# Residual work of a binary ResNet block moved between VectorE, ScalarE and TensorE

## The chip, the cores and the metric

The kernel runs on all 8 cores of one Trainium2 chip. Every core runs the same program on its own data and none waits for another. The time is that of the slowest core, in device microseconds (us); each profile shows the slowest core of one execution. TensorE is the matrix engine, VectorE (DVE in the profile) and ScalarE (ACT) work element by element, GpSimd (POOL) does the same more slowly and can't reach PSUM, and SyncE (SP) issues the DMAs.

## What is computed

One residual block with two binarized 3x3 convolutions, on x of shape (32, 256, 28, 28), cut to what matters:

```python
a1 = binary_activation(x, alpha_a1, beta_a1)                  # sign
out = batchnorm(conv3x3(a1, binarize_weight(w1)), g1, b1)
x1 = maxout(out + x, pos1, neg1)                              # pos*relu(v) - neg*relu(-v)
a2 = binary_activation(x1, alpha_a2, beta_a2)
out = batchnorm(conv3x3(a2, binarize_weight(w2)), g2, b2)
return maxout(out + x1, pos2, neg2)
```

The batch norms take mean and variance over all 32 images. Each core computes the first convolution for all 256 channels of all images, since the second one needs them all, and the second convolution, and so the output, for its own 32 channels alone.

## The kernel before

The 256 channels are two halves (o = 0 lower, o = 1 upper) of 128 partitions, and an image is 784 pixels of each. Four images form a quad (g), because four times 32 own channels fill 128 partitions.

**First phase** (to about 257 us): the first convolution of every image by TensorE, kept in SBUF as 16-bit integers, with its statistics. The change doesn't touch it.

**Second phase** (265 to 409 us): one loop over m, written out by hand for each engine in its own order; semaphores join the engines. Iteration m belongs to step (m - 6) % 4 of quad (m - 6) // 4 of the second convolution, which runs behind the images. For image m:

- TensorE (`finish_spread`, L583) puts the correction of the first batch norm into PSUM for each half (`spread`, L517, small products). For the upper half it first adds x with an fp32 product against the identity (`finish_input`, L580, four matmul records), unless `upper_by_vector(m)` (L260) holds. Then it does a piece of the second convolution (`products2`, L609; `channel_sums`, L503).
- VectorE, in this order: `larger_sign(m - 3)` (L1107), which takes the larger of two sign planes of an earlier image in SBUF and hands that image to TensorE; `normalize(m, 0)` (L1094), which scales the integers of the lower half and adds PSUM; the quad's own work (step 1: a cast of channel sums, L1133; step 2: `copy_z2`, L1127; step 3: `statistics2`, L1150); `add_upper(m)` (L1102) if VectorE has the upper half, which adds x from SBUF to the correction in PSUM, in place; `normalize(m, 1)`.
- GpSimd: `add_input(m)` (L1400) adds x to the lower half once `normalize(m, 0)` is done; in steps 2 and 3 also a box sum of 392 columns each (L1322, L1325).
- ScalarE: `signs2(m)`, four sign planes (L802, L804), once `normalize(m, 1)` and `add_input(m)` are done and `larger_sign(m - 2)` has freed a buffer.
- SyncE: loads both halves of x(m + 3) into the buffers that image m frees (L374), the upper one first, and moves the own 32 channels of image m into the quad's residual x1 (L417). It waits for each of these in order.

The first six iterations, in which the second convolution has not begun, are called the ramp below.

**The residual of the second layer.** x1(g) holds the sums ahead of the maxout, for a quad's own channels, 128 x 784 fp32. For the quads of `ON_PE` (3 to 6), ScalarE computes a Relu (L877) and TensorE adds two products with diagonal matrices in the close (`residual`, L690). For those of `ON_VECTOR` (0, 1, 2, 7) VectorE does it in the second phase, in step 0 of that quad (m = 6, 10, 14, 34): `own_branch(g)` (L1113) writes max(x1, 0) times a slope into a spare plane, between `normalize(m, 0)` and `normalize(m, 1)`, and `own_maxout(g)` (L1122) adds x1 times another slope to it, after `normalize(m, 1)`. Nothing reads the result before the close.

**The close.** From m = 32 on no image is left, and TensorE finishes the second convolution. VectorE takes the last statistics in two halves (L1150), the second after TensorE's last product. Then TensorE, which has waited for `own_bent` (ScalarE's four Relus) and `slopes_made`, starts the residual products (L690), with one product of statistics among them, on which VectorE's coefficients wait; diagonal products (L710), ScalarE's bend and line of each quad (L893, L895), VectorE's last sum (L1278) and the store follow.

The choice of the engine for the upper half, and the waits on it, before:

```python
def upper_by_vector(m):
    return (m - START) % QUAD == QUAD - 1      # START = 6, QUAD = 4: m = 1, 5, 9, ...

add = o == 1 and not upper_by_vector(m)        # TensorE
if add and m:
    finish_input(m)
spread(prod[:, o, :, :], m, o, start=not add).then_inc(fin_term, 1)
```

Of the kernel before, what the change touches and what calls it, by code (L numbers as in the profile page):

```python
# [44 lines left out]
START = 6  # L45
# [38 lines left out]
def binary_resnet_block(nc, x, w1, w2, params, ident16, rows16, const32, out):  # L84
# [5 lines left out]
    with ctx:  # L90
# [3 lines left out]
        def sem(name):  # L94
            return ctx.enter_context(nc.semaphore(name))
# [103 lines left out]
        def x1(g):  # L199
            return conv[:, QUAD * g + 1, :, :].rearrange("p o f -> p (o f)").bitcast(fp32)  # L200

        def spare(g, k):
            return conv[:, QUAD * g + 2 + k, :, :].rearrange("p o f -> p (o f)").bitcast(fp32)
# [55 lines left out]

        def upper_by_vector(m):  # L260

            return (m - START) % QUAD == QUAD - 1

        def chan_quad(n):

# [65 lines left out]
        relu_ready = sem("relu_ready")  # L331
        slopes_made = sem("slopes_made")
        own_bent = sem("own_bent")
        total_used = sem("total_used")
        out_ready = sem("out_ready")
        out_stored = sem("out_stored")
# [27 lines left out]
        @block.sync  # L364
        def _(sp):
            part = FAN // W1_PARTS

            def load_x(n):
                sp.dma_start(xs[:, n % X_SLOTS, :, :].rearrange("p o f -> p (o f)"), x[n]).then_inc(
                    x_loaded[n % X_SLOTS], 16)  # L370

            def load_half(m, o):

                sp.dma_start(xs[:, m % X_SLOTS, o, :], x[m, :, o * PIX:(o + 1) * PIX]).then_inc(  # L374
                    half_loaded[o][m % X_SLOTS], 16)

            for o in range(HALVES):
                for c in range(W1_PARTS):
                    sp.dma_start(wraw[:, o, c * part:(c + 1) * part],
                                 w1[o * 128:(o + 1) * 128, c * part:(c + 1) * part]).then_inc(w1_loaded[o][c], 16)  # L380
            for k in range(X_SLOTS):
                load_x(k)
            sp.dma_start(w2raw, w2).then_inc(w2_loaded, 16)
            sp.dma_start(masks[:, :, :].rearrange("p a b -> p (a b)"), rows16[:, 128:128 + TILE].bitcast(fp16)).then_inc(masks_loaded, 16)
            sp.dma_start(place[:, :, 0, :], rows16[:, 128 + TILE:].bitcast(bf16).rearrange(
                "p (j m) -> p j m", j=QUAD)).then_inc(ones_loaded, 16)
            for k in range(X_SLOTS, IMAGES):

                sp.wait_ge(q_ready, k - X_SLOTS + 1)
                load_x(k)  # L390
            sp.wait_ge(q_ready, IMAGES)
            for m in range(X_SLOTS):
                for o in (1, 0):
                    load_half(m, o)

            sp.wait_ge(stat_term, IMAGES)
            sp.wait_ge(box_edged, QUADS)
            for at, lo, hi in mask_rows:
                end = at + hi - lo
                one = rows16[at:end, 128:128 + TILE].bitcast(fp16).rearrange("p (g f) -> p g f", g=1)  # L400
                sp.dma_start(box[at:end, :, :], one.to_broadcast([hi - lo, QUADS, TILE])).then_inc(mask_rows_loaded, 16)
            for m in range(IMAGES):
                g, j = m // QUAD, m % QUAD

                for o in (1, 0):
                    if o == 0:
                        sp.wait_ge(x_added, m + 1)
                    elif upper_by_vector(m):
                        sp.wait_ge(upper_added, m // QUAD + 1)
                    else:  # L410
                        sp.wait_ge(fin_term, 2 * m + 2)
                    if m + X_SLOTS < IMAGES:
                        load_half(m + X_SLOTS, o)


                sp.wait_ge(fin_used, 2 * (QUAD * g + 1) + 2)
                sp.dma_start(x1(g)[OWN * j:OWN * j + OWN, :], late[0:OWN, m % V_SLOTS, 0, :]).then_inc(own_moved[j], 16)  # L417
            for g in FINAL_ORDER:
                sp.wait_ge(out_ready, FINAL_ORDER.index(g) + 1)
                sp.dma_start(out[g], x1(g)).then_inc(out_stored, 16)  # L420
            sp.wait_ge(out_stored, 16 * QUADS)
# [293 lines left out]
        def _(act):  # L715
# [155 lines left out]

            for m in range(IMAGES):
                signs2(m)
            for g in ON_PE:
                for j in range(QUAD):
                    act.wait_ge(own_moved[j], 16 * (g + 1))
                nc.scalar.activation(spare(g, 1), x1(g), ACT.Relu).then_inc(own_bent, 1)  # L877
            act.wait_ge(z2_stat, QUADS)
            for r in range(2):
# [19 lines left out]
        def _(dve):  # L899
# [207 lines left out]
                tt(inner(m), inner(m), other_sign[:, m % 2, :].rearrange("p (o r c) -> p o r c", o=HALVES, c=SIDE),  # L1107
                   ALU.max).then_inc(q2_ready, 1)

            def own_branch(g):  # L1110
                for j in range(QUAD):
                    dve.wait_ge(own_moved[j], 16 * (g + 1))
                ts(spare(g, 0), x1(g), 0.0, own_bend, ALU.max, ALU.mult).then_inc(straight_ready, 1)  # L1113

            def make_slopes():
                dve.wait_ge(q2_ready, IMAGES)
                ts(neg_diagonal, ident32, own_neg, None, ALU.mult)
# [25 lines left out]
            def statistics2(g):  # L1143
                if g < QUADS - 1:
                    dve.wait_ge(z2_copied, g + 1)
                for r in range(2):
                    if g == QUADS - 1:

                        dve.wait_ge(z2_done if r else first_done, g + 1 if r else 1)
                    last = nc.vector.bn_stats(zst[:, g, r, :], z2(g)[:, TILE * r:TILE * r + TILE] if g < QUADS - 1 else  # L1150
                                              z2_bank(g, r)[:, 0:TILE])
                last.then_inc(z2_stat, 1)
# [84 lines left out]
            for m in range(IMAGES + 3 * QUAD):  # L1237
                g, step = (m - START) // QUAD, (m - START) % QUAD
                if 0 <= m - 3 < IMAGES:
                    larger_sign(m - 3)  # L1240
                if m < IMAGES:
                    normalize(m, 0)
                if step == 0 and g in ON_VECTOR:
                    own_branch(g)
                if step == 1 and 0 <= g < QUADS:
                    copy_channel_sums2(g)
                    if g == QUADS - 1:
                        last_box_sums()
                if step == 2 and 0 <= g - 1 < QUADS - 1:
                    copy_z2(g - 1)  # L1250
                if m < IMAGES and upper_by_vector(m):
                    add_upper(m)
                if step == 3 and 0 <= g - 1 < QUADS and m < IMAGES:
                    statistics2(g - 1)
                if m < IMAGES:
                    if upper_by_vector(m):
                        dve.wait_ge(upper_added, m // QUAD + 1)
                    normalize(m, 1)
                if step == 0 and g in ON_VECTOR:
                    own_maxout(g)  # L1260
                if m == IMAGES + 2:
                    make_slopes()
                if step == 3 and 0 <= g - 1 < QUADS and m >= IMAGES:
                    statistics2(g - 1)
            norm_coefficients2()
# [245 lines left out]
```

## Time and profile before

| | |
|---|---|
| median of 3 runs | 433.14 us (432.95 to 434.71) |
| the profiled execution, its own time | 433.12 us |
| its span on the slowest core, first to last instruction | 431.3 us |
| spans of the 8 cores | 427.9 to 431.3 us |
| busy: TensorE, VectorE, ScalarE, GpSimd | 86%, 91%, 82%, 37% |

A row of the timeline gives the start, the duration, the engine, the line of the kernel and the tiles; "x2" merges two neighbours, and a bracket tells how long the engine sat idle before and what ended it. Instructions of one engine overlap by a little in these rows, since the next one begins before the last results of the one ahead are written. A wait inside an instruction that has begun counts as its duration, not as idle time. PEclk is the granted TensorE clock as a share of full speed.

### The profile page before, as it was taken

To read this page: it belongs to the slowest core of one execution; us is meant where nothing else is said; L and a number is where in the kernel's file an instruction comes from. 1 tells how busy PE (TensorE), PEld (TensorE's weight loads), DVE (VectorE), ACT (ScalarE), POOL (GpSimd) and SP (SyncE) were. 2 spreads that over 40 slices of the span, in tenths; PEclk is the share of its full clock that TensorE was granted. 3 is DMA by queue.
4 is the path that set the end of the run, shared out by engine and by line. 5 is a ranking of instruction groups with operands and counts; after the bars stand their busy time and mean duration, and the time that the engine had idled before them with its cause. 6 is when DMAs were issued, how large, how long until landed. Compare 5 with 4: busy or idle time off the path is not lost. (4 is left out here: it accounts for less than half of the span.)

```text
span 431.3 us, 8445 instructions; the slowest of 8 cores (427.9 to 431.3 us)
## 1 busy us (share of the span) xinstructions
PE 369.6 (86%) x3257; PEld 191.1 (44%) x3257; DVE 391.8 (91%) x613; ACT 351.6 (82%) x467; POOL 158.1 (37%) x184
## 2 busy tenths in 40 slices
PE   0189899899999999999999733669989899999994
PEld 0145455455555554545555411224444444445552
DVE  3679989999999999999999997789999999999786
ACT  1989988789899999989977632997898999999346
POOL 7005730540300403007034222454665666665041
PEclk9999989999999999999999975869999999999999
DMA  8978242424244242342060011767758668761016
GB/s 199 338 219 293 76 143 84 137 88 150 81 145 150 74 150 85 141 147 79 2 200 25 1 31 38 239 203 241 223 159 276 192 205 263 211 203 31 2 39 261
DMA packets 19294, 62.77 MB, mean 146 GB/s; under 512 B 3206, under 2 KB 4022, under 8 KB 19126
## 3 DMA queue, kind: packets, MB, share of 16 engines
q1 hardware_dynamic: 18678, 61.92, 45.6%
q8 instruction: 26, 0.43, 0.4%
q10 hardware_dynamic: 576, 0.30, 0.3%
q14 instruction: 14, 0.11, 0.1%
HBM read 55.79 MB, written 3.21 MB: 137 GB/s over the span
## 5 line engine op out<-in xcount | busy, mean ns | idle before, releaser
L565 PE MATMUL prod<-q,w1t 128*128 128x392 f16 (+3 forms) x1152 | 199.7, 331 | 0.6 <-ACT w1t L824 0.6
L565 PEld LDWEIGHTS prod<-q,w1t 128*128 128x128 f16 x1152 | 109.9, 98 | 83.5 <-issue 12.6
L1400 POOL TENSOR_TENSOR late<-late,xs 128x784 f32<-128x784 f32 x32 | 60.5, 1890 | 68.5 <-DVE late L1094 68.5
L802 ACT ACTIVATE q<-late,small 128x784 f16<-128x784 f32 x64 | 66.2, 1035 | 10.9 <-DVE q L1107 6.9
L1094 DVE SCALAR_TENSOR_TENSOR late<-conv,small,prod 128x784 f32<-128x784 int16 x64 | 64.9, 1020 | 6.2 <-PE prod L517 5.7
L765 ACT ACTIVATE late<-late 128x784 f32<-128x784 f32 x64 | 54.6, 853 | 18.3 <-DVE late L1013 17.7
L1013 DVE SCALAR_TENSOR_TENSOR late<-term,small,conv 128x784 f32<-128x784 f32 x60 | 61.6, 1027 | 6.5 <-PE term L517 6.5
L804 ACT ACTIVATE w1t<-late,small 128x784 f16<-128x784 f32 x64 | 65.7, 1027 | 0.0
L1006 DVE TENSOR_TENSOR conv<-conv,late 128x1568 int16<-128x1568 int16 x64 | 64.9, 1014 | 0.1
L998 DVE SCALAR_TENSOR_TENSOR late<-late,prod 128x784 int16<-128x784 int16 x64 | 61.7, 963 | 2.9 <-ACT late L760 2.6
L760 ACT ACTIVATE late<-prod 128x784 int16<-128x784 f32 x64 | 52.4, 819 | 10.2 <-PE prod L565 10.1
L1315 POOL TENSOR_TENSOR vert<-sums 128x420 f16<-128x420 f16 x8 | 7.3, 907 | 143.5 <-ACT sums L784 143.5
L724 ACT ACTIVATE q<-xs,small 128x1568 f16<-128x1568 f32 x32 | 53.9, 1685 | 0.6 <-DMA xs<-x 0.6
L580 PE MATMUL prod<-xs,c 128*128 128x392 f32 x96 | 41.9, 563 | 6.6 <-DVE late L1094 6.4
L1107 DVE TENSOR_TENSOR q<-q,w1t 128x1568 f16<-128x1568 f16 x32 | 42.1, 1317 | 0.5 <-ACT w1t L804 0.5
L609 PE MATMUL prod<-q,w2t 128*32 128x378 f16 (+3 forms) x792 | 37.7, 327 | 0.4 <-DVE conv L1127 0.4
L517 PE MATMUL prod<-box,place 64*128 64x392 f16 x132 | 23.3, 355 | 9.4 <-DVE late L1094 5.5
L998 DVE SCALAR_TENSOR_TENSOR conv<-conv,prod 128x784 int16<-128x784 int16 x32 | 30.9, 964 | 0.2 <-ACT conv L760 0.2
L760 ACT ACTIVATE conv<-prod 128x784 int16<-128x784 f32 x32 | 26.0, 814 | 6.0 <-PE prod L565 5.6
L580 PEld LDWEIGHTS prod<-xs,c 128*128 128x128 f32 x96 | 17.8, 206 | 22.8 <-DVE late L1094 11.0
L609 PEld LDWEIGHTS prod<-q,w2t 128*32 128x32 f16 x792 | 19.1, 96 | 13.5 <-issue 3.9
L517 PEld LDWEIGHTS prod<-box,place 64*128 64x128 bf16 x132 | 6.3, 94 | 36.2 <-issue 21.7
(231 smaller groups left out, 387.6 us busy)
## 6 DMA issues: line engine op xcount, KB each, us to landing
xs<-x SPq DMA_DIRECT2D x32, 784.0 KB, 4.4
xs<-x SPq DMA_DIRECT2D x64, 392.0 KB, 4.9
conv<-late SPq DMA_DIRECT2D x32, 98.0 KB, 4.8
out<-conv SPq DMA_DIRECT2D x8, 392.0 KB, 2.5
conv<-w SPq DMA_DIRECT2D x6, 384.0 KB, 9.1
conv<-w SPq DMA_DIRECT2D x1, 1152.0 KB, 18.8
c<-const ACTq DMA_DIRECT2D x1, 192.0 KB, 10.0
box<-rows SPq DMA_DIRECT2D x2, 85.8 KB
```

Of the source, the lines that this page charges most:

```text
L565: last = nc.tensor.matmul(prod[:, i, r, 0:TILE].rearrange(rc, c=SIDE)[:, part[0], part[1]], w1c[:, GROUP_CHUNKS * i + c, :], window(n, h, ...
L580: nc.tensor.matmul(prod[:, 1, r, 0:TILE], ident32, xs[:, m % X_SLOTS, 1, TILE * r:TILE * r + TILE], start=True, stop=False)
L609: last = nc.tensor.matmul(z2_bank(g, r)[OWN * j:OWN * j + OWN, 0:TILE].rearrange(rc, c=SIDE)[:, part[0], part[1]], w2t[:, h, tap, :], wind ...
L760: nc.scalar.activation(to.rearrange("p (r c) -> p r c", r=2), prod[:, i, :, 0:TILE], ACT.Copy, scale=1.0 / PACK).then_inc(upper_ready, 1)
L765: nc.scalar.activation(z[:, o, :], z[:, o, :], ACT.Square, accum_out=zsq[:, o, n:n + 1]).then_inc(squared, 1)
L802: nc.scalar.activation(inner(m)[:, o, :, :], late[:, slot, o, :].rearrange(rc, c=SIDE), ACT.Sign, bias=bias_sign[:, o:o + 1], scale=scale_ ...
L804: last = nc.scalar.activation(other_sign[:, m % 2, o * PIX:(o + 1) * PIX], late[:, slot, o, :], ACT.Sign, bias=bias_sign[:, o:o + 1], scal ...
L998: stt(to.rearrange("p (r c) -> p r c", r=2), up.rearrange("p (r c) -> p r c", r=2), -PACK, prod[:, i, :, 0:TILE], ALU.mult, ALU.add).then_ ...
L1006: tt(whole, whole, hl[:, n % 2, i - 1, :, :].rearrange("p o f -> p (o f)"), ALU.add).then_inc(ready, 1)
L1013: stt(z[:, o, :].rearrange("p (r c) -> p r c", r=2), stat_bank(n)[:, :, 0:TILE], boxval[:, o:o + 1], conv[:, n, o, :].rearrange("p (r c) - ...
L1094: stt(late[:, slot, o, :].rearrange("p (r c) -> p r c", r=2), conv[:, m, o, :].rearrange("p (r c) -> p r c", r=2), scale[:, o:o + 1], prod ...
L1400: tt(late[:, slot, 0, :], late[:, slot, 0, :], xs[:, m % X_SLOTS, 0, :], ALU.add).then_inc(x_added, 1)
```

## The change

Every second image (odd m, 16 of 32) has its upper half added by VectorE, where it was every fourth (m = 1, 5, 9, ...). The new ones are m = 3, 7, ..., 31, all in step 1. For them TensorE leaves out `finish_input`, VectorE does `add_upper` and waits for it before `normalize(m, 1)`, and SyncE waits for `add_upper` where it waited for TensorE.

`own_branch` is gone from VectorE. ScalarE computes the same plane with a `Relu` and then a `Copy` scaled by a per-partition factor, for the four quads of `ON_VECTOR`, after the last `signs2` and ahead of the `Relu`s of `ON_PE`. `own_maxout` leaves the loop's steps 0: the first three run in m = 34, 35 and 36, the fourth between the two halves of the last statistics.

```diff
--- before.py
+++ after.py
@@ -259,7 +259,7 @@
 
         def upper_by_vector(m):
 
-            return (m - START) % QUAD == QUAD - 1
+            return m % 2 == 1
 
         def chan_quad(n):
 
@@ -331,6 +331,7 @@
         relu_ready = sem("relu_ready")
         slopes_made = sem("slopes_made")
         own_bent = sem("own_bent")
+        own_positive = sem("own_positive")
         total_used = sem("total_used")
         out_ready = sem("out_ready")
         out_stored = sem("out_stored")
@@ -406,7 +407,7 @@
                     if o == 0:
                         sp.wait_ge(x_added, m + 1)
                     elif upper_by_vector(m):
-                        sp.wait_ge(upper_added, m // QUAD + 1)
+                        sp.wait_ge(upper_added, m // 2 + 1)
                     else:
                         sp.wait_ge(fin_term, 2 * m + 2)
                     if m + X_SLOTS < IMAGES:
@@ -871,9 +872,13 @@
 
             for m in range(IMAGES):
                 signs2(m)
-            for g in ON_PE:
+            for g in ON_VECTOR:
                 for j in range(QUAD):
                     act.wait_ge(own_moved[j], 16 * (g + 1))
+                nc.scalar.activation(spare(g, 0), x1(g), ACT.Relu).then_inc(own_positive, 1)
+                act.wait_ge(own_positive, ON_VECTOR.index(g) + 1)
+                nc.scalar.activation(spare(g, 0), spare(g, 0), ACT.Copy, scale=own_bend).then_inc(straight_ready, 1)
+            for g in ON_PE:
                 nc.scalar.activation(spare(g, 1), x1(g), ACT.Relu).then_inc(own_bent, 1)
             act.wait_ge(z2_stat, QUADS)
             for r in range(2):
@@ -1107,11 +1112,6 @@
                 tt(inner(m), inner(m), other_sign[:, m % 2, :].rearrange("p (o r c) -> p o r c", o=HALVES, c=SIDE),
                    ALU.max).then_inc(q2_ready, 1)
 
-            def own_branch(g):
-                for j in range(QUAD):
-                    dve.wait_ge(own_moved[j], 16 * (g + 1))
-                ts(spare(g, 0), x1(g), 0.0, own_bend, ALU.max, ALU.mult).then_inc(straight_ready, 1)
-
             def make_slopes():
                 dve.wait_ge(q2_ready, IMAGES)
                 ts(neg_diagonal, ident32, own_neg, None, ALU.mult)
@@ -1144,6 +1144,8 @@
                 if g < QUADS - 1:
                     dve.wait_ge(z2_copied, g + 1)
                 for r in range(2):
+                    if g == QUADS - 1 and r:
+                        own_maxout(ON_VECTOR[3])
                     if g == QUADS - 1:
 
                         dve.wait_ge(z2_done if r else first_done, g + 1 if r else 1)
@@ -1240,8 +1242,6 @@
                     larger_sign(m - 3)
                 if m < IMAGES:
                     normalize(m, 0)
-                if step == 0 and g in ON_VECTOR:
-                    own_branch(g)
                 if step == 1 and 0 <= g < QUADS:
                     copy_channel_sums2(g)
                     if g == QUADS - 1:
@@ -1254,12 +1254,15 @@
                     statistics2(g - 1)
                 if m < IMAGES:
                     if upper_by_vector(m):
-                        dve.wait_ge(upper_added, m // QUAD + 1)
+                        dve.wait_ge(upper_added, m // 2 + 1)
                     normalize(m, 1)
-                if step == 0 and g in ON_VECTOR:
-                    own_maxout(g)
                 if m == IMAGES + 2:
                     make_slopes()
+                    own_maxout(ON_VECTOR[0])
+                if m == IMAGES + 3:
+                    own_maxout(ON_VECTOR[1])
+                if m == IMAGES + 4:
+                    own_maxout(ON_VECTOR[2])
                 if step == 3 and 0 <= g - 1 < QUADS and m >= IMAGES:
                     statistics2(g - 1)
             norm_coefficients2()
```

## Rows read from the trace of the kernel before

**Rows 1.** The page's first line, and the busy time, share and instructions of each engine.
```profile
span 431.3 us, 8445 instructions; the slowest of 8 cores (427.9 to 431.3 us)
...
PE 369.6 (86%) x3257; PEld 191.1 (44%) x3257; DVE 391.8 (91%) x613; ACT 351.6 (82%) x467; POOL 158.1 (37%) x184
```

**Rows 2.** Timeline of VectorE in steps 0 and 1 of a quad without residual work.
```profile
357.17 1.83 DVE L1107 TENSOR_TENSOR q<-q,w1t 128x1568 f16<-128x1568 f16 x1
358.92 1.02 DVE L1094 SCALAR_TENSOR_TENSOR late<-conv,small,prod 128x784 f32<-128x784 int16 x1
359.86 0.58 DVE L1133 CAST vert<-term 128x420 f16<-128x420 f32 x1
...
361.36 1.43 DVE L1107 TENSOR_TENSOR q<-q,w1t 128x1568 f16<-128x1568 f16 x1
362.71 1.02 DVE L1094 SCALAR_TENSOR_TENSOR late<-conv,small,prod 128x784 f32<-128x784 int16 x1
```

**Rows 3.** The same with residual work (m = 10), and an addition to the upper half ahead of it.
```profile
301.86 0.97 DVE L1102 TENSOR_TENSOR prod<-xs,prod 128x784 f32<-128x784 f32 x1
302.86 1.03 DVE L1094 SCALAR_TENSOR_TENSOR late<-conv,small,prod 128x784 f32<-128x784 int16 x1
...
305.66 0.62 DVE L1113 TENSOR_SCALAR conv<-conv,small 128x784 f32<-128x784 f32 x1
...
307.14 1.69 DVE L1122 SCALAR_TENSOR_TENSOR conv<-conv,prm 128x784 f32<-128x784 f32 x1
308.76 0.96 DVE L1107 TENSOR_TENSOR q<-q,w1t 128x1568 f16<-128x1568 f16 x1
309.64 1.02 DVE L1094 SCALAR_TENSOR_TENSOR late<-conv,small,prod 128x784 f32<-128x784 int16 x1
```

**Rows 4.** Timeline of GpSimd beside those two stretches.
```profile
305.91 2.09 POOL L1400 TENSOR_TENSOR late<-late,xs 128x784 f32<-128x784 f32 x1 [0.38 <-DVE late L1094]
...
356.30 1.87 POOL L1400 TENSOR_TENSOR late<-late,xs 128x784 f32<-128x784 f32 x1 [1.94 <-DVE late L1094]
360.08 1.87 POOL L1400 TENSOR_TENSOR late<-late,xs 128x784 f32<-128x784 f32 x1 [1.92 <-DVE late L1094]
```

**Rows 5.** Timeline of VectorE at m = 6.
```profile
288.03 0.62 DVE L1113 TENSOR_SCALAR conv<-conv,small 128x784 f32<-128x784 f32 x1
290.51 1.03 DVE L1094 SCALAR_TENSOR_TENSOR late<-conv,small,prod 128x784 f32<-128x784 int16 x1 [1.86 <-PE prod L517]
291.46 1.03 DVE L1122 SCALAR_TENSOR_TENSOR conv<-conv,prm 128x784 f32<-128x784 f32 x1
```

**Rows 6.** Timeline of TensorE: the start of its closing run, and the first residual product.
```profile
395.95 3.12 PE L609 MATMUL prod<-q,w2t 128*32 128x392 f16 x72 [0.41 <-DVE conv L1127]
...
408.54 1.58 PE L690 MATMUL prod<-conv,w1t 128*128 128x392 f32 x4
```

**Rows 7.** The chain that ended last: where it passes to ScalarE.
```profile
418.64 0.92 ACT conv L893
```

**Rows 8.** Timeline of TensorE in the ramp: the fp32 product of x and what lies between.
```profile
278.08 1.55 PE L580 MATMUL prod<-xs,c 128*128 128x392 f32 x4 [0.88 <-DVE late L1094]
...
284.39 0.51 PE L517 MATMUL prod<-box,place 64*128 64x392 f16 x2 [2.48 <-DVE late L1094]
...
287.05 2.98 PE L580 MATMUL prod<-xs,c 128*128 128x392 f32 x4
```

**Rows 9.** One stretch by engine: busy us, then granted TensorE clock, DMA share, GB/s.
```profile
283.00:291.00 8.00, 6.61 (x44) 2.53 (x48) 6.10 (x8) 8.00 (x9) 3.96 (x2) 0.57 0.55 168
```

**Rows 10.** Timeline of ScalarE in the close: Relus, and a bend and a line.
```profile
398.78 3.09 ACT L877 ACTIVATE conv<-conv 128x784 f32<-128x784 f32 x4
...
414.55 0.95 ACT L893 ACTIVATE conv<-conv,small 128x784 f32<-128x784 f32 x1 [2.83 <-DVE conv L1272]
415.41 1.03 ACT L895 ACTIVATE conv<-conv,small,prm 128x784 f32<-128x784 f32 x1
```

**Rows 11.** Timeline of VectorE: the second half of the last statistics.
```profile
408.64 0.57 DVE L1150 BATCH_NORM_STATS2 zst<-prod 128x6 f32<-128x392 f32 x1 [1.90 <-PE prod L625]
```

## The prediction, made before the changed kernel was run

> **What bounds the kernel now.** The time per engine on the page comes first: VectorE is busy 91% of the span [rows 1]. A share is an average, so the timeline of VectorE in the second phase comes next. There it has no idle time: every instruction starts some 0.08 us before the one ahead of it ends, which is also how I take spacings below (an instruction of 1.02 costs 0.94). One quad of images costs what its VectorE list costs, so there each microsecond added or removed should count in full, unless something is hidden in a duration.
>
> Something is. `larger_sign` (L1107) takes 0.96 us in one place and 1.83 or 1.43 in others [rows 2, 3]. GpSimd's timeline explains it: `add_input` (L1400) starts 0.25 us after `normalize(m, 0)` ends and runs 1.87 us [rows 4]; the long `larger_sign` ends 0.75 to 0.85 us after GpSimd has finished (356.30 + 1.87 = 358.17, next instruction at 358.92; 360.08 + 1.87 = 361.95, next at 362.71). So `larger_sign` waits in its own busy time for GpSimd. `own_maxout` does the same: 1.69 us at 307.14 [rows 3], where GpSimd ran to 308.00, and 1.03 at 291.46 [rows 5]. `add_upper` doesn't: 0.97 at 301.86 with `add_input` beginning 0.25 us into it. Work that VectorE does ahead of a `larger_sign` while GpSimd runs is therefore partly paid for already, and work removed there partly only uncovers the wait.
>
> The Trainium skill, SBUF — State Buffer, section "Who interferes with whom", states that a VectorE instruction with two SBUF inputs contends with a GpSimd instruction that reads SBUF, that the first to issue keeps the port pair for its whole instruction, and that one with at most one SBUF input does not contend. By that rule the two-input L1107 and L1122 wait and `add_upper`, with one input in PSUM, does not; the rows agree (1.83 against 0.96, and 0.97). By the rule the sum is the 434.5 below; reading the busy times at face value gives the 437.8 of the second rival.
>
> After the loop the end is set elsewhere: TensorE runs from 395.95, after 0.41 us of waiting for VectorE [rows 6], with no further gap to the residual products, then the products of the residual with one small statistics product among them, and ScalarE from 418.64 [rows 7].
>
> **The change, part by part.** VectorE's loop first.
>
> *Removed at m = 10 and 14.* With residual work, `normalize(m, 0)` ends at 305.66 and the next image's `normalize` starts at 309.64: 3.98 us [rows 3]. Without it (the quads from m = 18 on), it ends at 356.05 (0.25 before GpSimd's 356.30) and the next starts at 358.92: 2.87 [rows 2, 4]. Gain 1.11 each, not the 2.3 of the two instructions' durations: `larger_sign` inherits the wait. Together 2.2.
>
> *Removed at m = 6.* `own_branch` (288.03) lies in a wait of 1.86 us for TensorE that ends at 290.51 either way: 0. `own_maxout` there costs 1.03 less 0.08: gain 0.95 [rows 5]. The fourth pair (m = 34) lay beside TensorE's closing run: 0.
>
> *Added: `add_upper` at m = 3, 7, ... 31.* An `add_upper` followed at once by the `normalize` that waits for it takes 1.00 (302.86 - 301.86) [rows 3]. In step 1 the stretch from the cast (359.86) to the next `normalize` (362.71) is 2.85 now [rows 2]. With the change it is cast 0.53 + 1.00 + `normalize` 0.94 + an unhindered `larger_sign` 0.91 = 3.38, because `larger_sign` now starts at about 362.3, after GpSimd's 361.95. Cost 0.53. Seven times (m = 7 to 31): 3.7. At m = 3 no cast stands in the step, so `larger_sign` still starts ahead of GpSimd's end, as at 357.17, and the wait hides it: 0. SyncE now issues the upper half of x(m+3) after `add_upper` instead of after TensorE's product, about 1 us later, with three images to spare, and ahead of a load that waits for GpSimd's still later `add_input`; nothing else is queued later. Loop: 3.7 - 2.2 - 0.95 = **+0.5**.
>
> *TensorE in the loop.* Eight images lose the fp32 product of x (1.55 us an image [rows 8]). TensorE had slack there; what waited for it, `normalize(m, 1)` at even m, still does. From m = 7 on: 0. In the ramp it matters through the clock. The same product takes 1.55 at 278.08 and 2.98 at 287.05 [rows 8], and the mean granted clock from 283 to 291 is 0.57, so most of that stretch is at the lower level (0.50, 1.2 GHz) [rows 9]; ahead of it the engine had done short pieces and waited 2.48 us [rows 8]. With the product of m = 3 gone, that of m = 4 comes after a stretch as thin. I take it as slow, as the row that it is nearest to: 1.4 longer, and it starts 0.8 later because `normalize(3, 1)` does; `normalize(4, 1)` comes 1.6 later, and the wait of the following `larger_sign` for GpSimd (0.9 to 1.0, as at 357.17 [rows 2]) takes up all but **+0.6**. Ends: 0 if the clock stays up; -2.3 if the clock then also stays up for m = 6, as the 1.5 us of product 287.05 and as much of the sums ahead of it shrink until VectorE itself (288.0) bounds `normalize(6, 1)`.
>
> *The close: ScalarE.* Four pairs of `Relu` and scaled `Copy` are put ahead of the four `Relu`s that TensorE's residual waits for. ScalarE starts those at 398.78 and takes 3.09, to 401.87 [rows 10]; TensorE asks for them at 408.54 (the L690 that starts there [rows 6]): slack 6.7. A `Relu` from SBUF costs 0.77 by those four (3.09 / 4), 0.85 to its end; its hand-over 0.03, as from 301.86 + 0.97 to 302.86 [rows 3]. The scaled `Copy` is not in the trace: without such an operand 0.77, with a scale and a bias 0.95 (1.03 less 0.08), with one per-partition operand 0.86 (415.41 - 414.55) [rows 10]. I take 0.86 as nearest: 1.74 a pair, 7.0 in all (6.6 to 7.3). With ScalarE's start 0.4 later and TensorE's request 0.5 later, 7.0 + 0.4 - 6.7 - 0.5 = **+0.2** on the residual, the statistics product behind it and so everything up to the end (0 to 0.6).
>
> *The close: VectorE.* Three `own_maxout`s of 0.95 (GpSimd idle there) go between casts and copies that TensorE needs only for its last corrections, some 3 us ahead of 408.54, and each waits for a ScalarE pair: about 401.0, 402.8, 404.5 and 406.5. The cast of m = 35 leaves its place by 0.2. The fourth stands between the last two statistics, where VectorE has 1.90 us of idle [rows 11]; it begins at about 408.0 and ends at 408.9, where the last product arrives at 409.1: 0. Without that cover it would cost 0.95.
>
> Sum: 0.5 + 0.6 + 0.2 = +1.3 on a span of 431.3, 432.6; with the 1.8 us that lie around it (433.12 for the profiled execution, 0.02 from the median of the runs), **434.5**.
>
> **Rivals.**
>
> *The clock of the close (slower).* TensorE, freed of m = 31's product, runs out of work some 1.6 us sooner, near 393.9, and waits for VectorE's copy at 396.3: 2.4 us in place of 0.41 [rows 6]. The 2.48 us wait of the ramp lay in a stretch in which the clock fell [rows 8, 9]. If it falls here, the densest TensorE stretch runs at the lower level. The mean of 0.57 over the 8 us of the ramp is 3.4 us of work lost. 437.9. Against: ahead of this gap TensorE is dense, ahead of that one it was not. It decides from a gap of about 2.5 us on. Chance 0.12.
>
> *The wait is not returned (slower).* If `larger_sign` stays as long behind the added instruction, because GpSimd's work moves with it, each of the seven costs 1.00 and not 0.53: +3.3, 437.8. Against: `add_input` is released by `normalize(m, 0)`, which stands ahead of the added instruction. Chance 0.12.
>
> *The ramp runs warm (faster than my sum).* The clock up through m = 4 and m = 6: 434.5 - 0.6 - 2.3 = 431.6. For: less idle after a slow m = 4 product. Against: the slowest core counts, and all eight must be so lucky. Chance 0.12.
>
> *Removed work counts in full.* If `larger_sign` does not inherit the wait at m = 10 and 14, the gain there is 4.3 instead of 2.2: 432.4, and with the warm ramp 429.5. Against: from m = 18 on the rows show the inherited wait. Chance 0.08.
>
> **How the numbers follow.** The forecast has 0.56. A measurement of this kernel can tell some 0.5%, 2.2 us, from no change: 431.0 to 435.3. My case lies inside it; so do most of the warm ramp and half of the fourth case. Both slower rivals lie outside, and the top of my own terms (0.6 of ScalarE, a fourth `own_maxout` uncovered) reaches 435.8. Faster 0.10, same 0.64, slower 0.26. The range takes in the warm ramp and my terms' upper end with part of the slower rivals: 431.5 to 436.8.
>
> **What would show it.** Right: in the quads from m = 18 the distance from cast to cast grows by 0.5; `larger_sign` of step 1 falls to 0.97 and that of step 0 at m = 10 and 14 rises to 1.8; the residual products start 0.2 us after ScalarE's last `Relu` would let them or at once. Wrong: a growth of 1.0 (wait not returned); a granted clock under 1 between 394 and 409; the x product of m = 4 at 1.55 us; VectorE's last statistics starting right behind an `own_maxout` instead of behind TensorE.

## The result: slower by 0.75%, and the profile after

The changed kernel takes 437.37 us (median of 5 runs, 436.01 to 437.44), the kernel before 433.88 (5 runs): ratio 1.0075, 95% interval 1.0054 to 1.0096. The forecast was 434.5, in a range of 431.5 to 436.8. The time lies outside the range, on the slower side. Ratios in this document, and the median of 430.43 further down, leave out three executions of 450.59 to 454.59 us in which the cores of one die ran at a lower clock.

The page of the profiled execution (437.44 us; to be read beside [rows 1]):

```profile
span 435.6 us, 8393 instructions; the slowest of 8 cores (431.0 to 435.6 us)
...
PE 361.8 (83%) x3225; PEld 186.9 (43%) x3225; DVE 392.3 (90%) x617; ACT 358.9 (82%) x475; POOL 156.1 (36%) x184
```

The cores now lie 4.6 us apart, where they lay 3.4 apart before. Spans and mean granted clocks by core (columns named in the first line):

```profile
core: us from the first to the last instruction, mean granted TensorE clock
core 0: 431.0 us, clock 0.950
core 1: 434.6 us, clock 0.943
core 2: 435.6 us, clock 0.943
core 3: 433.4 us, clock 0.946
core 4: 434.8 us, clock 0.946
core 5: 431.0 us, clock 0.953
core 6: 431.5 us, clock 0.954
core 7: 431.7 us, clock 0.950
```

Cores 1 to 4 are longer, and they are the four with the lowest clocks. The other four stand at 431.0 to 431.7, on average 1.4 above the eight cores of before (mean 429.9), which is about what was forecast. The rest happens on half of the cores only, and the time of the kernel is that of the unlucky ones. The timeline of TensorE at the closing run, core 2 (start, duration, then idle time before it and what ended it; [rows 6] is the same place before):

```profile
392.73 3.12 PE L610 MATMUL prod<-q,w2t 128*32 128x392 f16 x72
398.62 4.71 PE L610 MATMUL prod<-q,w2t 128*32 128x392 f16 x72 [2.77 <-DVE conv L1127]
...
412.86 1.58 PE L691 MATMUL prod<-conv,w1t 128*128 128x392 f32 x4
```

Two groups of 72 matmuls of the same shape: 3.12 us ahead of a gap of 2.77 us, 4.71 behind it. Windows around them on the same core (stretch, length, busy time of PE, weight load, VectorE, ScalarE, GpSimd, then granted clock, DMA share, GB/s):

```profile
396.00:398.00 2.00, 0.00 (x0) 0.00 (x0) 2.00 (x3) 1.24 (x3) 1.92 (x2) 1.00 0.22 50
398.00:400.00 2.00, 1.39 (x36) 0.91 (x40) 2.00 (x5) 2.00 (x3) 0.33 (x1) 0.99 0.00 0
400.00:403.00 3.00, 3.00 (x44) 1.72 (x40) 1.78 (x4) 2.97 (x4) 0.00 (x0) 0.50 0.02 5
403.00:406.00 3.00, 3.00 (x62) 1.47 (x56) 1.52 (x3) 2.94 (x5) 0.00 (x0) 0.94 0.00 0
```

On this core the granted clock stays at 1.00 through the gap and the first matmuls behind it, falls to 0.50 (1.2 GHz) once the work is running again, and is back within some 3.5 us. On core 3 it is 0.50 from the start of that work (396.5 to 398.0, the first 20 matmuls). Cores 1, 3 and 4 take 4.7 to 4.8 for the same 72; cores 0, 5, 6 and 7 take 3.12 to 3.15 behind the same gap, 2.77 to 2.82 us on all eight.

A second, shorter gap stands in each quad of the loop, ahead of the image after the new `add_upper`. The last quad of core 2, TensorE and the windows:

```profile
378.88 2.38 PE L581 MATMUL prod<-xs,c 128*128 128x392 f32 x4 [1.41 <-DVE late L1099]
```

```profile
376.00:379.00 3.00, 1.39 (x27) 0.58 (x20) 2.96 (x5) 3.00 (x4) 1.86 (x1) 1.00 0.94 289
379.00:383.00 4.00, 4.00 (x26) 1.50 (x30) 3.81 (x6) 3.56 (x5) 2.23 (x2) 0.57 0.80 255
```

The fp32 product takes 2.38 in place of the 1.55 that it takes at full clock. This fall happened in 2 of the 48 quads (six quads on eight cores): in the last one here, which lasts 17.63 us and not 16.56, and in the first one of core 1, 17.36 and not 15.75.

To compare kernels I cut each core's timeline at the same instructions: ramp (first `normalize` of phase two to the first cast of channel sums), loop (six quads, to the seventh cast), restart (to the first of the 72 matmuls behind the gap), residual (from there to the first residual product), end (to the last instruction). Slowest core against slowest core, the span grew 4.3 us: ramp -0.4, loop +1.85 (0.78 of VectorE's list, 1.07 of the clock), restart +0.8, restart to residual +1.65 (1.6 of it the clock, which here covers the 0.4 that ScalarE costs on the cores whose clock stayed up), end 0, and 0.4 ahead of the phase.

### The profile page after: what moved, and what is told of

Read it like the earlier page. It is cut to its first block, busy times and chain, and to the rows that moved or that the text cites. A ratio compares the mean times of both kernels' runs of the same rounds, so it can differ in the third digit from the quotient of the medians.

```text
span 435.6 us, 8393 instructions; the slowest of 8 cores (431.0 to 435.6 us)
## 1 busy us (share of the span) xinstructions
PE 361.8 (83%) x3225; PEld 186.9 (43%) x3225; DVE 392.3 (90%) x617; ACT 358.9 (82%) x475; POOL 156.1 (36%) x184
## 4 chain that ended last, share of the span: by engine, by line
DVE 41%; PE 32%; issue 14%; ACT 9%; DMA 3%; SPq 1%; ACTq 0%; DVEq 0%
PE prod L566 12%; DVE late L1003 8%; DVE late L1099 7%; PE prod L581 6%; DVE late L1018 6%; DVE conv L1011 5%; DVE conv L1003 4%; PE prod L610 4%; DVE q L1112 3%; DMA conv<-w 3%; DVE prod L1107 3%; PE term L504 3%; ACT q L725 2%; PE prod L518 2%; PE prod L504 2%
## 5 line engine op out<-in xcount | busy, mean ns | idle before, releaser
L1018 DVE SCALAR_TENSOR_TENSOR late<-term,small,conv 128x784 f32<-128x784 f32 x60 | 61.7, 1028 | 6.4 <-PE term L518 6.4
L581 PE MATMUL prod<-xs,c 128*128 128x392 f32 x64 | 31.0, 617 | 13.9 <-DVE late L1099 13.8
L610 PE MATMUL prod<-q,w2t 128*32 128x378 f16 (+3 forms) x792 | 39.9, 341 | 2.8 <-DVE conv L1127 2.8
L1112 DVE TENSOR_TENSOR q<-q,w1t 128x1568 f16<-128x1568 f16 x32 | 38.4, 1199 | 1.2 <-ACT w1t L805 1.2
L518 PE MATMUL prod<-box,place 64*128 64x392 f16 x132 | 24.2, 375 | 10.8 <-DVE late L1099 6.9
L581 PEld LDWEIGHTS prod<-xs,c 128*128 128x128 f32 x64 | 13.0, 225 | 26.2 <-DVE late L1099 19.1
```

The source lines that it names most:

```text
L581: nc.tensor.matmul(prod[:, 1, r, 0:TILE], ident32, xs[:, m % X_SLOTS, 1, TILE * r:TILE * r + TILE], start=True, stop=False)
L610: last = nc.tensor.matmul(z2_bank(g, r)[OWN * j:OWN * j + OWN, 0:TILE].rearrange(rc, c=SIDE)[:, part[0], part[1]], w2t[:, h, tap, :], wind ...
L1018: stt(z[:, o, :].rearrange("p (r c) -> p r c", r=2), stat_bank(n)[:, :, 0:TILE], boxval[:, o:o + 1], conv[:, n, o, :].rearrange("p (r c) - ...
```

## The experiments

The theory after this reading: the forecast's list of VectorE is right, and the clock behind the two gaps is the rest. The rivals: the list itself costs more (the wait for GpSimd is not returned), or the moved residual work does it, by ScalarE or by the close. All medians stand beside runs of the kernel before on the same chip (433.57 for the first four, 433.77 and 433.6 for the others).

### The two halves of the change apart

Only the residual moved; from the changed kernel:

```diff
-            return m % 2 == 1
+            return (m - START) % QUAD == QUAD - 1
...
-                        sp.wait_ge(upper_added, m // 2 + 1)
+                        sp.wait_ge(upper_added, m // QUAD + 1)
```

(and the same constant in VectorE's wait.) Expected:

> Only the residual work of VectorE is moved; the upper halves are divided as before. Theory 'clock' (the loss beyond the forecast is TensorE at its lower clock, in gaps that the missing products of x open): TensorE keeps its products, so the gap ahead of its closing run stays under 1 us, the 72 matmuls after it take 3.1 us on all cores, quads at m = 10 and 14 are 1.1 us shorter, the others 16.07 as before, ScalarE's added pairs cost the close 0.2 to 0.4; about 431.0, 2.9 under the kernel before. Rival 'ScalarE' (the seven us put ahead of the last Relus make the loss): 434 or more, with the first residual product late. Rival 'counts in full': 429.

Only the upper halves; the reverse edit on the kernel before. Expected:

> Only the upper halves of m = 3, 7, ... 31 go to VectorE; the residual work stays in steps 0. Theory 'clock': each quad is 0.5 us longer than before (3.2 for six, 0.8 at the last), and on several of the cores the closing run's 72 matmuls take 4.7 us and a quad a further 1.1 to 1.6; 438.5 to 440.5. Rival 'VectorE' (only its own work counts): 437.9, all cores with 3.1 us for the 72 matmuls. Rival 'ScalarE': within 1 us of the kernel before.

Measured, the residual alone: 431.52, ratio 0.9952 (0.9940 to 0.9965). Its closing run has the gap of before (0.40) and takes 3.12 on all cores. The upper halves alone: 440.05, ratio 1.0148 (1.0135 to 1.0162), gap 2.8, and 4.73 to 4.79 for the 72 matmuls on four cores, 3.12 on the other four; five cores also lose 1.6 us in the first quad (18.46 against 16.85 us). So the slowdown is of the upper halves, and the moved residual pays. By the quad, on cores whose clock did not fall in it, in us:

| quad from cast to cast | 1st | 2nd | 3rd to 6th |
|---|---|---|---|
| before | 16.35 | 17.17 | 16.04 to 16.07 |
| residual alone | 15.25 | 16.50 | 16.05 to 16.07 |
| upper halves alone | 16.85 | 17.67 | 16.54 to 16.56 |
| the whole change | 15.74 | 16.57 | 16.54 to 16.56 |

One `add_upper` more costs 0.49 to 0.50 per quad. The removed residual work is worth 1.10 in the first quad (m = 10) and 0.67 in the second (m = 14). Why less in the second, the timeline of VectorE in the residual-only kernel shows, core 2, at m = 10 (beside [rows 3]), and then at m = 11 and 13 in the second quad:

```profile
306.67 1.03 DVE L1099 SCALAR_TENSOR_TENSOR late<-conv,small,prod 128x784 f32<-128x784 int16 x1 [0.74 <-PE prod L518]
...
310.86 1.03 DVE L1099 SCALAR_TENSOR_TENSOR late<-conv,small,prod 128x784 f32<-128x784 int16 x1 [0.58 <-PE prod L518]
...
317.86 0.98 DVE L1107 TENSOR_TENSOR prod<-xs,prod 128x784 f32<-128x784 f32 x1 [0.26 <-PE prod L518]
```

VectorE, with two instructions fewer, has caught up with TensorE, which has the product of x to do at m = 10 and at m = 11. The 0.74 us at m = 10 lie under GpSimd's time and cost nothing. In the second quad TensorE sets the pace: it is busy 16.48 us of that quad's 16.58 on this core, and the waits at m = 11 and 13 are not all hidden under others. In the whole change TensorE has no product of x at m = 11, and the second quad gains as much as the first. The changed kernel, core 2, at m = 10:

```profile
305.23 1.02 DVE L1099 SCALAR_TENSOR_TENSOR late<-conv,small,prod 128x784 f32<-128x784 int16 x1
306.55 1.03 DVE L1099 SCALAR_TENSOR_TENSOR late<-conv,small,prod 128x784 f32<-128x784 int16 x1 [0.30 <-PE prod L518]
307.49 1.63 DVE L1112 TENSOR_TENSOR q<-q,w1t 128x1568 f16<-128x1568 f16 x1
309.04 1.02 DVE L1099 SCALAR_TENSOR_TENSOR late<-conv,small,prod 128x784 f32<-128x784 int16 x1
```

The wait is 0.30 and `larger_sign` takes 1.63, the wait for GpSimd within it: from the end of the first `normalize` (306.25) to the start of the next image's (309.04) there are 2.79 us, where the forecast had 2.87. Both waits lie under the same end, GpSimd's.

### Filling the gaps

A kernel with useless matmuls in the gap keeps TensorE busy and leaves everything else as it is. The changed kernel with 22 of them ahead of the closing run's restart:

```diff
+            def fill(g, count):
+                pe.wait_ge(chan_copied, QUADS + g + 1)
+                for _ in range(count):
+                    nc.tensor.matmul(term[:, 0, 0:256], ident, c16[:, 0:256], start=True, stop=True)
...
+                        if g == QUADS - 2 and r == 1:
+                            fill(g, 22)
                         pe.wait_ge(z2_copied, g - 1 + r)
```

> The changed kernel with 22 matmuls of 256 columns, whose result nobody reads, in the gap of 2.8 us ahead of TensorE's closing run. Theory 'clock': the 72 matmuls after it take 3.1 us on all cores and none loses the 1.6 us there; only the gap in step 1 of the quads still costs single cores 1.1 to 1.6; 435.5 to 436.3. Rival 'VectorE': the gap is a symptom, the time stays at 437.4, or rises by what the added matmuls delay.

The same, and 11 more in each quad's gap of 1.4 us:

```diff
+                    if m < IMAGES:
+                        fill(g, 11)
```

> As the kernel with the filled closing gap, and 11 more such matmuls in each quad's gap of 1.4 us ahead of the product of x in step 2. Theory 'clock': after the ramp no core shows a granted clock under 1, every quad from m = 18 on takes 16.56 us on every core, the spread of the cores shrinks; 434.8 to 435.5. Rival 'VectorE': 437.4. If the added matmuls delay VectorE, the quads get longer than 16.6 on all cores alike.

Measured: 435.12 (ratio 1.0038, 1.0025 to 1.0052) and 435.26 (1.0034, 1.0022 to 1.0047). TensorE with the close filled, core 2 (the group of useless matmuls runs to the gap):

```profile
394.27 2.58 PE L602 MATMUL term<-c 128*128 128x256 f16 x22
397.15 3.12 PE L617 MATMUL prod<-q,w2t 128*32 128x392 f16 x72 [0.31 <-DVE conv L1134]
410.14 1.55 PE L698 MATMUL prod<-conv,w1t 128*128 128x392 f32 x4 [0.34 <-ACT conv L889]
```

```profile
400.00:403.00 3.00, 3.00 (x68) 1.46 (x64) 2.62 (x5) 2.94 (x5) 0.00 (x0) 1.00 0.00 0
```

Work added, time gained: the clock is 1.00 where it was 0.50, the 72 matmuls take 3.12 on all eight cores, and the kernel is 1.6 us shorter by the two ratios (0.0037 of 433.6), the price of one fall. Filling the gaps of the loop as well makes the quads alike on all cores (98.53 to 98.58 us for six), where one core of the first filled kernel had lost 1.6 us in its first quad; the time is the same within the intervals. Those falls are rare but for the first quad: in the profiles of the five kernels with this gap unfilled (the change, the upper halves alone, the first filled kernel and the next two below) 9 of 40 first quads have one, and 1 of 200 later quads. Whether they set the time depends on the core that has one.

Is it the length of the gap? Eleven in place of 22:

```diff
-                            fill(g, 22)
+                            fill(g, 11)
```

> As the kernel with the filled closing gap, with 11 of the 22 unread matmuls: 1.2 us of the gap are filled, 1.6 left. If the length of the gap decides, most cores keep the clock (the gap of 1.4 us in step 1 cost it on 2 of 48 occasions in the profile of the changed kernel and the one of 2.8 on 4 of 8 cores), and the time is near 435.3; if any gap of over 1 us costs it as often, half of the cores still take 4.7 us for the 72 matmuls, and the time stays at 437.4.

434.88 (1.0027, 1.0015 to 1.0039). TensorE, core 4:

```profile
394.97 1.38 PE L602 MATMUL term<-c 128*128 128x256 f16 x11
397.86 3.12 PE L617 MATMUL prod<-q,w2t 128*32 128x392 f16 x72 [1.51 <-DVE conv L1134]
```

A gap of 1.51 us here cost the clock on none of the eight cores; one of 2.8 us on four of eight in two kernels. But length alone does not decide: the gaps of 1.4 us in the loop, with short pieces ahead of them, cost it on cores 0 and 3 of this kernel too, in the first quad (17.37 and 17.34 us).

And with useful work in place of the useless: the last new image, m = 31, given back to TensorE.

```diff
-            return m % 2 == 1
+            return m % 2 == 1 and m < IMAGES - 1
```

> The changed kernel, but the upper half of the last image, m = 31, gets its x from TensorE again. Theory 'clock': TensorE's gap ahead of the closing run shrinks from 2.8 to some 0.4 us, so the 72 matmuls take 3.1 on all cores, and VectorE's copy ahead of it comes 0.8 earlier; 437.4 less 1.6 less 0.8 = 435.0 or a little under, below the kernel with the filled gap by the 0.8. Rival 'VectorE': only the 0.8, 436.6.

434.05 (1.0008, 0.9997 to 1.0020). The closing run starts after 0.41 us again, 3.95 us behind the seventh cast as before (4.73 with the change), and takes 3.12 to 3.15 on all eight cores:

```profile
391.39 1.58 PE L581 MATMUL prod<-xs,c 128*128 128x392 f32 x4
392.90 0.34 PE L518 MATMUL prod<-box,place 64*128 64x392 f16 x2
393.17 3.12 PE L610 MATMUL prod<-q,w2t 128*32 128x392 f16 x72
396.70 3.13 PE L610 MATMUL prod<-q,w2t 128*32 128x392 f16 x72 [0.41 <-DVE conv L1127]
```

One of the eight added images carries nearly all of the loss: 2.9 us by the ratios, 1.6 of them the clock (from the filled kernel) and 0.8 the later restart; the 0.5 left over is within the intervals of the two ratios.

### Is it GpSimd that the sign planes wait for?

The kernel before, in which GpSimd adds x to 8 of 784 columns of each lower half (the other 776 are left without x):

```diff
-                tt(late[:, slot, 0, :], late[:, slot, 0, :], xs[:, m % X_SLOTS, 0, :], ALU.add).then_inc(x_added, 1)
+                tt(late[:, slot, 0, 0:8], late[:, slot, 0, 0:8], xs[:, m % X_SLOTS, 0, 0:8], ALU.add).then_inc(x_added, 1)
```

> The kernel before, but GpSimd adds x to 8 of the 784 columns of each lower half only, so the other 776 lack x. If larger_sign and own_maxout wait inside their durations for GpSimd's addition, every larger_sign but those beside a box sum takes 0.97 us, own_maxout 1.03, and a quad from m = 18 on shrinks from 16.07 to 15.2, where ScalarE (four images of 3.8) takes over as the bound. If their lengths have another cause, they and the quads stay as they are.

One execution, 431.02 us. All 32 `larger_sign`s and the four `own_maxout`s (duration in ns: least, median, greatest):

```profile
L1107 DVE TENSOR_TENSOR q<-q,w1t x32: 958/968/1172, 275.5 to 397.0; 128x1568 f16<-128x1568 f16 x32
```

```profile
L1122 DVE SCALAR_TENSOR_TENSOR conv<-conv,prm x4: 1026/1029/1034, 292.6 to 398.5; 128x784 f32<-128x784 f32 x4
```

In the kernel before the same lines show 961/1078/2030 and 1028/1364/1697. So the long durations are waits for GpSimd, as [rows 2 to 4] were read. But the quads did not all shrink by them: the first and third did, to 15.0 us, the second went from 17.17 to 16.30, and the last three stand at 16.0, where 16.04 to 16.07 stood. VectorE's timeline in step 1 says why:

```profile
355.55 0.97 DVE L1107 TENSOR_TENSOR q<-q,w1t 128x1568 f16<-128x1568 f16 x1
356.67 1.03 DVE L1094 SCALAR_TENSOR_TENSOR late<-conv,small,prod 128x784 f32<-128x784 int16 x1 [0.16 <-PE prod L517]
357.62 0.59 DVE L1133 CAST vert<-term 128x420 f16<-128x420 f32 x1
358.79 1.03 DVE L1094 SCALAR_TENSOR_TENSOR late<-conv,small,prod 128x784 f32<-128x784 int16 x1 [0.58 <-PE prod L517]
```

VectorE waits for TensorE instead. A window of the kernel before, one of its quads from m = 18 on, had said so (columns as above):

```profile
355.10:371.10 16.00, 15.84 (x225) 7.40 (x224) 15.91 (x19) 15.26 (x16) 9.85 (x6) 1.00 0.75 227
```

TensorE is busy 15.84 us of 16.00, VectorE 15.91. Where TensorE sets the pace a quad takes 16.0, where VectorE does, 16.04 to 16.07: the two lists had been balanced to within 0.07 us.

### With the clock held up on both sides

The ramp of the second phase runs partly at the lower clock in the kernel before too [rows 8, 9]. Useless matmuls of 256 columns, 36 between the phases and 59 in the ramp's waits, hold it up there:

```diff
+            RAMP = {(1, 0): 6, (1, 1): 2, (2, 0): 3, (2, 1): 9, (3, 1): 7, (4, 0): 3, (4, 1): 7, (5, 0): 5, (5, 1): 5, (6, 0): 12}
+            def warm(count):
+                for _ in range(count):
+                    nc.tensor.matmul(term[:, 0, 0:256], ident, c16[:, 0:256], start=True, stop=True)
...
+            pe.wait_ge(place_ready, 1)
+            warm(36)
...
+                    warm(RAMP.get((m, 1), 0))
```

In the residual-only kernel, expected:

> The kernel in which only the residual work is moved, with unread matmuls also in TensorE's gaps between the two phases and in the ramp (m = 1 to 6). Theory 'clock': the fp32 products of m = 2, 4 and 6 take 1.55 us in place of up to 2.98, the ramp (first normalize to first cast) falls from 26.4 to 28.2 us, by core, to 24.5 to 25.5 on all of them, and the time from 431.5 to 429.5. If VectorE or ScalarE bounds the ramp at either clock: 431.5. If the added matmuls hold up the corrections: slower than 431.5.

Measured: 427.71, ratio 0.9863 (0.9846 to 0.9880), 6.1 us less than before, the fastest kernel of this study, faster than the kernel before and the changed one. Its ramp is 24.7 us on all cores, where the residual-only kernel has 26.4 to 28.2. The time is 1.8 under the expected 429.5: the slowest core of the residual-only kernel had a ramp of 27.6, so 2.9 us go there and not 2, and the second quad is 0.5 shorter as well (16.08), for a reason that was not sought. Windows of its ramp, the second beside [rows 9], where the clock was 0.57:

```profile
264.00:270.00 6.00, 5.21 (x44) 3.07 (x43) 3.88 (x8) 2.72 (x4) 2.45 (x2) 0.97 0.27 71
283.00:291.00 8.00, 6.89 (x76) 3.10 (x80) 7.82 (x8) 8.00 (x10) 3.73 (x2) 1.00 0.67 208
```

The whole change with the ramp warmed and both gaps filled, expected:

> The changed kernel with unread matmuls in all gaps of TensorE: between the phases, in the ramp (m = 1 to 6), in step 2 of each quad and ahead of the closing run. Theory 'clock': the granted clock is 1.00 from 266 us to the end on all cores; ramp 24.7 to 25.0, first to seventh cast 98.55, cast to restart 4.73; about 431.7, 5.7 under the changed kernel as it stands. Rival 'VectorE': no lower than the 435.2 of the kernel with the two filled gaps.

The kernel before with the ramp warmed, expected:

> The kernel before with the same unread matmuls between the phases and in the ramp (its later gaps are 0.4 us at most). Theory 'clock': ramp 25.7 to 26.0 on all cores in place of 27.4 to 29.2, loop and close as before; about 431.1. Then, with the clock up in both, the change as a whole costs 0.4 to 0.9 us (0.95 of own_maxout gained at m = 6, 0.8 lost in the loop, 0.8 ahead of the closing run), where the kernels as they stand differ by 3.5. Rival 'VectorE': the difference stays above 2.5.

Measured: 431.26 (0.9949, 0.9935 to 0.9963) and 430.43 (0.9937, 0.9918 to 0.9956). The clock was not quite held up everywhere: on cores 0 and 3 of the changed kernel it fell once more in the ramp, which takes 25.5 us there and 24.7 on the other six (25.9 on all eight in the kernel before). So compared, the change costs 0.8 by the medians and 0.5 by the ratios, whose intervals overlap: no difference that these runs can tell. By segments, on the cores without that fall: ramp -1.1, loop +0.8, restart +0.8, residual and end together 0, sum +0.5.

## Why the prediction was wrong, point by point

**The step that failed** is "TensorE in the loop", which ends in "From m = 7 on: 0", and the clock rival behind it. The forecast saw that TensorE, "freed of m = 31's product, runs out of work some 1.6 us sooner", put the gap at 2.4 us (it is 2.8) and described the fall, but gave it 0.12, because "ahead of this gap TensorE is dense, ahead of that one it was not". The row at 392.73 shows the engine dense ahead of the gap (72 matmuls in 3.12 us), and the clock still fell behind it on four of eight cores. The sign that the prediction had named for itself, a granted clock under 1 between 394 and 409, is the row of 0.50 at 400. With eight cores, a fall on half of them is nearly certain to set the time: in each of the five runs the longest core has a mean clock of 0.943, and it was core 2, 1, 4, 6 and 4 (where it fell is shown for the first, which was profiled). The price was off as well: 1.6 us, since the clock recovers within 3.5 us, where the forecast charged a mean of 0.57 over the length of the ramp's stretch and got 3.4. It also missed that a smaller gap in every quad (1.41 us) can do the same; on the slowest core of the profiled execution that was another 1.07. That the time came out within 0.6 of this rival's 437.9 is therefore luck in part: half of its price, and the fall in the loop and the later restart for the rest.

The slack itself was read wrongly: with TensorE busy 15.84 us of 16.00, "TensorE had slack there" was nearly false before the change in the last three of the six quads. The change made it true, by up to 1.55 us for each image taken away; that is the idle time behind which the clock fell.

**What held.** `add_upper`: 0.49 to 0.50 per quad, forecast 0.53; the second rival (1.00 per quad, 437.8) fell with it, though the time came out near its number. The residual at m = 10 and 14: with the upper halves moved as well, the first two quads shrink by 1.11 and 1.10, forecast 1.11 each (16.85 to 15.74, 17.67 to 16.57); the fourth rival fell (it wanted twice that). The Trainium skill, SBUF — State Buffer, "Who interferes with whom", states that a VectorE instruction with two SBUF inputs contends with a GpSimd instruction that reads SBUF, and that one with at most one SBUF input, outside the modes that use two ports, does not; the runs agree. With GpSimd's large additions gone, the two-input `larger_sign` takes 0.97 in the median (1.17 at most) and `own_maxout` 1.03; `add_upper`, with one input in PSUM, takes 0.962 to 0.979 in all 16 places of the changed kernel.

**The ramp**: -0.39 in the mean of the cores, forecast -0.35 (-0.95 at m = 6, +0.6 for the slow product of m = 4). Single cores range from 27.2 to 29.2 in the two kernels, so a difference of this size is hardly clear of chance, and the agreement is not a confirmation. The product of m = 4 was slow as forecast, on all eight cores:

```profile
279.45 2.95 PE L581 MATMUL prod<-xs,c 128*128 128x392 f32 x4 [1.49 <-DVE late L1099]
```

In the kernel before it was as slow on cores 1 and 2 already, and 1.55 on the other six; the forecast had read the one profiled core. The third rival, a warm ramp, did not come by the change; with useless matmuls it came, and the ramp went from 28.0 in the mean to 24.7 on six cores.

**The close on ScalarE.** A pair takes 0.842 + 0.952, and pairs follow each other after 1.73 to 1.74, forecast 1.74:

```profile
401.44 0.84 ACT L878 ACTIVATE conv<-conv 128x784 f32<-128x784 f32 x1
402.32 0.95 ACT L880 ACTIVATE conv<-conv,small 128x784 f32<-128x784 f32 x1
403.18 0.84 ACT L878 ACTIVATE conv<-conv 128x784 f32<-128x784 f32 x1
...
408.37 3.09 ACT L882 ACTIVATE conv<-conv 128x784 f32<-128x784 f32 x4
```

The residual products started 0.4 late (the 0.34 of waiting for ScalarE in the filled kernel), forecast 0.2. It did not reach the end: wherever the products started late, the segment behind them is 0.3 to 0.4 shorter than before, as TensorE has a wait for the last statistics there that absorbs it. The fourth `own_maxout` lay in VectorE's idle time, as forecast: the last statistics wait for TensorE, not for it (core 2; 0.43 us of such waiting are left on core 5, whose clock stayed up).

```profile
411.18 1.02 DVE L1122 SCALAR_TENSOR_TENSOR conv<-conv,prm 128x784 f32<-128x784 f32 x1
412.96 0.57 DVE L1152 BATCH_NORM_STATS2 zst<-prod 128x6 f32<-128x392 f32 x1 [0.77 <-PE prod L626]
```

**The restart** came 0.8 later, forecast 0.53: the `larger_sign` ahead of the copy takes 1.28, and ends 0.84 after a GpSimd instruction of the box sums, once more the wait for GpSimd:

```profile
396.33 1.28 DVE L1112 TENSOR_TENSOR q<-q,w1t 128x1568 f16<-128x1568 f16 x1
```

```profile
395.94 0.83 POOL L1325 TENSOR_TENSOR hor<-vert 128x392 f16<-128x392 f16 x1
```

Without the clock the terms add up: the forecast is 1.003 of the time before, and the kernels with the closing gap filled are 1.0027 to 1.0038. Small misses cancel in it: the restart came 0.3 later than forecast, the six quads of the loop cost 0.2 less (0.8 against 6 x 0.53 less 2.2), and ScalarE's 0.2 did not reach the end. What stays open is which cores fall. The gap is the same on all eight, and the lowest clock is on another core from run to run. It need not be pure chance: with the upper halves alone, the four cores that fall at the close are four of the five that had fallen in the first quad. What tells a core that falls from one that doesn't was not tried.

## What to carry to other kernels

Taking work from TensorE where it is not the bound can cost time, if it opens a gap ahead of TensorE's densest stretch: price the gap by the clock behind it, and on eight cores take a fall that half of the cores suffer as certain. Test it with useless matmuls in the gap; if added work makes the kernel faster, it was the clock, and one piece of useful work left in place (here one image of the eight) does the same. Try the parts of a change apart: here one gained 2 us and the other lost 6.5.

## What the runs showed of the hardware

The clock fell behind a gap of 2.8 us that had 3.12 us of dense matmuls ahead of it, on half of the cores only. The moment differs: on core 2 it was still 0.99 in the first 1.4 us of work behind the gap, on core 3 it was 0.50 from the start of that work. Holding it up through the ramp, with 95 useless matmuls of 256 columns, was worth 2.7 to 3.9 us by the ratios (the kernel before, the whole change, the residual alone), more than the 2 us that the moved residual gained. And a wait for GpSimd shows as busy time of VectorE: of `larger_sign`'s 2.03 us at the longest in the kernel before, 0.97 is work.
